# Second norm, router, ranks and id scatters done tile by tile inside attention, expert weights loaded as laid out on the host

**Trace summary.** One profiled execution on the slowest core, in us unless ns is written; L12 is line 12 of the kernel. 1 busy time (PEld: TensorE's weight loads), 2 busy tenths in 40 slices (PEclk: granted clock), 3 DMA queues, 4 the chain that ended last, 5 costly groups with the idle time before them and its releaser, 6 DMA issues. The chain is left out here.

```text
span 2557.7 us, 41209 instructions
## 1 busy us (share of the span) xinstructions
PE 2015.2 (79%) x12275; PEld 1708.8 (67%) x12276; DVE 1600.7 (63%) x3169; ACT 1170.5 (46%) x2671; POOL 1143.9 (45%) x1154
## 2 busy tenths in 40 slices
PE   4699999999999999999999999997213148999100
PEld 3588888878888887888888888885213137777100
DVE  3577778776777877777787777765633333444455
ACT  1356556555565655656565556653000024444000
POOL 0624335443343543434355334351256446555576
PEclk8799999999999999999999999999555559999655
DMA  7222111221211212112122121211201155556344
GB/s 290 66 63 71 26 63 33 79 83 26 67 37 60 79 34 75 39 58 67 25 71 83 25 63 31 66 34 44 86 25 33 23 106 154 161 159 153 116 126 125
DMA packets 140234, 193.54 MB, mean 76 GB/s; under 512 B 50947, under 2 KB 103715, under 8 KB 135206
## 3 DMA queue, kind: packets, MB, share of 16 engines
q1 hardware_dynamic: 100390, 132.63, 18.3%
q0 software_dynamic: 17920, 37.84, 5.8%
q10 hardware_dynamic: 21760, 20.98, 2.4%
HBM read 104.79 MB, written 44.64 MB: 58 GB/s over the span
## 5 line engine op out<-in xcount | busy, mean ns | idle before, releaser
L552 ACT ACTIVATE probs<-s_ps,negmax 128x896 f32<-128x896 f32 (+7 forms) x512 | 380.1, 743 | 264.2 <-DVE negmax L609 261.2
L697 POOL TENSOR_TENSOR swapped<-swapped,sin_sb 128x512 f32<-128x512 f32 x160 | 205.9, 1287 | 613.5 <-DMA swapped<-raw 602.4
L615 DVE TENSOR_TENSOR pt<-ring,pt 128x512 fp32r<-128x512 f32 x576 | 388.6, 685 | 136.6 <-ACT pt L560 133.5
L560 ACT CAST pt<-ring 128x512 fp32r<-128x512 f32 x576 | 333.2, 588 | 196.9 <-PE ring L474 113.1
L609 DVE TENSOR_REDUCE negmax<-s_ps 128x1 f32<-128x896 f32 (+7 forms) x512 | 380.1, 750 | 54.5 <-PE s_ps L465 52.0
L474 PE MATMUL ring<-ident_sb,probs 128*128 128x128 f32 x2304 | 331.1, 274 | 6.2 <-DVE pt L615 3.0
L412 PE MATMUL s_ps<-kbuf,qbuf 128*128 128x512 f32 (+3 forms) x768 | 291.3, 379 | 15.9 <-POOL qbuf L710 15.9
L474 PEld LDWEIGHTS ring<-ident_sb,probs 128*128 128x128 f32 x2304 | 267.5, 140 | 45.2 <-DVE ysum L642 5.9
L414 PE MATMUL s_ps<-kbuf,qbuf 128*128 128x512 f32 (+3 forms) x768 | 267.0, 348 | 0.0
L413 PE MATMUL s_ps<-kbuf,qbuf 128*128 128x512 f32 (+3 forms) x768 | 265.8, 346 | 0.0
L412 PE MATMUL o_ps<-pt,vbuf 128*128 128x512 f32 x576 | 255.5, 444 | 7.1 <-DVE pt L615 6.3
(11 more groups left out here) (201 smaller groups left out, 4519.2 us busy)
## 6 DMA issues: line engine op xcount, KB each, us to landing
swapped<-raw SPq DMA_DIRECT2D x320, 128.0 KB, 2.3
wbuf<-wsplit SPq DMA_DIRECT2D x15, 1536.0 KB, 7.0
ydram<-y ACTq DMA_DIRECT2D x80, 256.0 KB, 2.5
wobuf<-wosplit SPq DMA_DIRECT2D x15, 1024.0 KB, 9.0
xacc<-in_L_attn_x_dram SPq DMA_DIRECT2D x8, 512.0 KB, 4.0
x<-xacc SPq DMA_DIRECT2D x8, 512.0 KB, 2.9
x_all<-x SPq DMA_DIRECT2D x4, 1024.0 KB, 9.5
h<-work SPq DMA_DIRECT2D x4, 1024.0 KB, 6.1
```

What stands on the lines that cost most here:

```text
L552: act.activation(turned_from(n, h, 0, w), scored(s, 0, w), ACT.Exp, bias=negmax[:, s % 8:s % 8 + 1], scale=1.0, accum_out=lsum[:, n % 4, h ...
L560: act.copy(pt[:, a % 2, 0, :], bank("turn", n, j)).then_inc(pthi_done, 1)
L615: dve.tensor_tensor(pt[:, a % 2, 1, :], bank("turn", n, j), f32(pt[:, a % 2, 0, :]), ALU.subtract).then_inc(pt_emptied, 1)
L697: pool.tensor_tensor(swapped[:, r % 2, :], swapped[:, r % 2, :], sin_sb[:, c * CW:(c + 1) * CW], ALU.mult).then_inc(sin_done, 1)
```

**Starting point.**

| what | value |
|---|---|
| median of 3 runs | 2540.26 us (2538.68 to 2553.3) |
| profiled execution: its own time / its span | 2559.49 us / 2557.7 us |
| PE / DVE / ACT / POOL busy | 2015.2 / 1600.7 / 1170.5 / 1143.9 us (79 / 63 / 46 / 45%) |
| mean granted TensorE clock | 0.887 of full |
| HBM read / written | 104.79 / 44.64 MB |

**Reference program.**

```python
h = _layernorm(x) * (1 + ca) + sa
x = x + ga * attention(h, Wq, Wk, Wv, Wo, head_scale)   # rotary, causal, 16 heads on 4 kv heads
h = _layernorm(x) * (1 + cb) + sb
logits = h @ router_w.T
rw, sel = top_k(softmax(logits), 4); rw = rw / sum(rw)
for e in range(32):
    w_tok = sum(where(sel == e, rw, 0))
    acc += w_tok * ((silu(h @ gate_w[e].T) * (h @ up_w[e].T)) @ down_w[e].T)
x = x + gb * acc
```

**Patch.**

`route_tokens` is gone. Its work per token tile becomes jobs of the attention plan (kinds `again`, `mod`, `stats2`, `rstd2`, `norm2`, `store h`, `turn h`, `copy h`, `logits`, `top`, `hot`, `weigh`, `weights`, `rank`, `slots`, `scatter`). The ranks run on over all tiles, tile after tile, with a running sum. The tables of tiles are computed at the end of attention, and the final positions in `combine`, one batch at a time. The host hands the gate, up, down and router weights over already transposed, and their loads go straight to their places: one half of gate and up into attention's plain buffers once the last rotation is done, the other half into the buffer of the probabilities once the last transpose is done, down at the start of `experts`. To make room, `xacc`, `z` and `hf` go from two buffers to one; attention's input rows are read a second time for the residual (`again`), and x1 is made in `ysum`.

```diff
 # jobs(): keys are places in time; the fourth argument is the length in units of 10 ns
-            add("SP", ("load", b, c), key, 350, [later(b >= 2, "store", b - 2, c)], 100)
+            add("SP", ("load", b, c), key, 350, [later(b, "center", b - 1, c * CH + CH - 1)], 100)
...
+        for t in range(T):
+            n, at = (b + 1) * NTILE - T + t, b * T + t
+            key, lazy = BEGIN[n + 1] + 300, BEGIN[n + 1] + 1500
+            add("SP", ("again", b, t), BEGIN[n] - 1000, 30, [later(at >= 2, "add", n - 2 if t >= 2 else n - 2 - NTILE + T)], 180)
+            add("DVE", ("stats2", b, t), key, 55, [("add", n), later(at >= 2, "norm2", *two)])
+            add("POOL", ("rstd2", b, t), key, 160, [("stats2", b, t)])
+            add("DVE", ("norm2", b, t), key, 80, [("rstd2", b, t), ("mod", b), later(at >= 2, "store h", *two), later(at >= 2, "turn h", *two)])
+            add("SP", ("store h", b, t), key, 30, [("norm2", b, t)], 180)
+            add("PE", ("turn h", b, t), lazy, 24, [("norm2", b, t), later(at, "logits", *one)])
+            add("ACT", ("copy h", b, t), lazy, 30, [("turn h", b, t)])
+            add("PE", ("logits", b, t), lazy, 60, [("copy h", b, t), later(at, "weights", *one), later(at, "slots", *one)])
+            add("DVE", ("top", b, t), lazy, 90, [("logits", b, t)])
+            add("DVE", ("hot", b, t), lazy, 80, [("top", b, t)])
+            add("ACT", ("weigh", b, t), lazy, 30, [("top", b, t)])
+            add("DVE", ("weights", b, t), lazy, 30, [("weigh", b, t)])
+            add("PE", ("rank", b, t), lazy, 20, [("hot", b, t)])
+            add("DVE", ("slots", b, t), lazy, 110, [("rank", b, t)])
+            for j in range(TOPK):
+                add("POOL", ("scatter", b, t, j), lazy, 126, [("slots", b, t)])
+
+    for k in range(WPIECES):
+        add("ACT", ("experts", k), BEGIN[TILES], 10, [("rot low", PROJ[-1], UNITS - 1)])
 # plan(): these kinds fill a bank of the ring of three
+FILLING = ("turn z", "turn h", "logits", "rank", "turn", "out", "project")
 # attention, TensorE
+            def fill_rank(b, t):
...
+                pe.matmul(into, ones[:], runsum[:], start=True, stop=False)
+                pe.matmul(into, tri_sb[:], mask[:], start=False, stop=True).then_inc(rank_filled, 1)
 # attention, ScalarE
+            def load_experts(k):
+                n = GU // WPIECES
+                if k == 0:
+                    act.wait_ge(rot_done, (G + 1) * UNITS)
+                    act.wait_ge(z_done, B * T)
+                act.dma_start(room_plain[:, k * n:(k + 1) * n], gu[1, :, k * n:(k + 1) * n]).then_inc(experts_loaded, 16)
+            act.wait_ge(pt_filled, pt_index(TILES, 0))
+            for k in range(WPIECES):
+                act.dma_start(room_probs[:, k * n:(k + 1) * n], gu[0, :, k * n:(k + 1) * n]).then_inc(experts_loaded, 16)
+            act.wait_ge(experts_loaded, 16 * 2 * WPIECES)
 # attention, VectorE: top 4 (one of six new functions)
+            def find_top(b, t):
+                at = b * T + t
+                dve.wait_ge(logits_filled, at + 1)
+                dve.tensor_copy(logits[:], bank("logits", b, t)[:, 0:E]).then_inc(top_steps, 1)
+                dve.wait_ge(top_steps, 4 * at + 1)
+                dve.max(top[:], logits[:]).then_inc(top_steps, 1)
+                dve.wait_ge(top_steps, 4 * at + 2)
+                dve.max_index(top_at[:], top[:], logits[:]).then_inc(top_steps, 1)
+                dve.tensor_scalar(diff[:], top[:, 0:TOPK], top[:, 0:1], None, ALU.subtract).then_inc(top_steps, 1)
 # attention, GpSimd
+            def scatter(b, t, j):
+                at = b * T + t
+                pool.wait_ge(slot_steps, 5 * at + 4)
+                pool.sem_inc(scatter_go, 1)
+                pool.indirect_dma_start(idtab, bass.IndirectOffsetOnAxis(ap=slot_all[:, at, j:j + 1], axis=0),
+                                        tok[:, at:at + 1], None).then_inc(scattered, 16)
...
+            pool.wait_ge(scattered, 16 * B * T * TOPK)
-def route_tokens(nc, banks, gw, uw, dw, wgu, wd, x1, x_all, rows_dram, rw, idtab, h2, tri, iota_e, ebase, tokens, ident_sb,
-                 w4_all, hot_all, rank_all, totals, iota_m, etab, offtab, pos_all):
...
 # experts
+            pe.wait_ge(weights_loaded, 16)
...
+            act.dma_start(wd[0:FI].rearrange("p e d -> p (e d)"), dn).then_inc(weights_loaded, 16)
 # combine, VectorE: before the first gather, then once a batch for the next one
+            def place_batch(b):
...
+            place_batch(0)
             for u in range(CU):
                 positions(u, u)
             with dve.Fori(0, B) as b:
+                place_batch(b + 1)
+                dve.wait_ge(x1_loaded, b * 16 + 16)
```

More of the change, by code:

```diff
@@ L30 @@
 ONE = 1
+E, TOPK, FI = 32, 4, 96
+NTOK = B * N
+NSLOT_TILES = NTOK * TOPK // P + E
+PACK, EBITS = 4, 5
+ID_TILES = NTOK * E // P
+PLACE_STEPS = 15
+WPIECES = 4
+GU = E * 2 * FI
+FU = 8
+LU = 2 * FU
+STORE_LAG = 4
 PROJ = ["K", "V", "Q0", "Q1", "Q2", "Q3"]
@@ L153, in jobs @@
-            add("DVE", ("shift", b, t), key, 64, [("turn z", b, t), later(at >= 2, *hf_free)])
+            add("DVE", ("center", b, t), key, 32, [("rstd", b, t // CH), later(at, *z_free)])
+            add("PE", ("turn z", b, t), key, 24, [("center", b, t), later(at, *hf_free), ht_free])
+            add("DVE", ("shift", b, t), key, 64, [("turn z", b, t), later(at, *hf_free)])
             add("ACT", ("shift high", b, t), key, 31, [("shift", b, t), ht_free])
             add("POOL", ("shift low", b, t), key, 70, [("shift high", b, t)])
-        for c in range(T // CH):
-            n = (b + 1) * NTILE - T + (c + 1) * CH - 1
-            add("SP", ("store", b, c), BEGIN[n + 1] + 1000, 300, [("add", n)], 50)
+        add("SP", ("mod", b), BEGIN[tile(T // 2)] - 500, 90, [later(b, "norm2", b - 1, T - 1)], 150)
@@ L200, in emptied @@
         return [("shift", *which)]
+    if kind == "turn h":
+        return [("copy h", *which)]
+    if kind == "logits":
+        return [("top", *which)]
+    if kind == "rank":
+        return [("slots", *which)]
     if kind == "turn":
@@ L220, in plan @@
                 what, key, took, needs, landing = queue[at[e][kind]]
-                if e == "PE" and kind in ("turn z", "turn", "out", "project") and len(fills) >= NRING:
+                if e == "PE" and kind in FILLING and len(fills) >= NRING:
                     needs = needs + emptied(fills[-NRING])
@@ L332, in attention @@
         olo_done = sem("olo_done")
-        gate_go = sem("gate_go")
         gated = sem("gated")
         acc_done = sem("acc_done")
+        totals_filled = sem("totals_filled")
+        place_steps = sem("place_steps")
+        columns_turned = sem("columns_turned")
+        tables_done = sem("tables_done")
+        experts_loaded = sem("experts_loaded")
+        spare = room_probs[:, GU:]
+        each = lambda k, n=1: spare[:, k * E:(k + n) * E]
+        totals, padded, ntiles, ones_e, upto, first = (each(k) for k in range(6))
+        padded_i = each(6, 2).bitcast(mybir.dt.int32).rearrange("p (o e) -> p o e", o=2)
+        passed, skipped = (each(k, 2).rearrange("p (o e) -> p o e", o=2) for k in (8, 10))
+        tile_of = each(12)[:, 0:8].rearrange("p (k m) -> p k m", m=2)
+        columns_of = each(13)[:, 0:4]
+        rows_of = spare[0:1, 14 * E:14 * E + 4 * P]
+        packed = spare[0:1, 14 * E + 4 * P:14 * E + 4 * P + NSLOT_TILES].rearrange("p (k w) -> p k w", k=PACK)
         def wqkv(half, k, col, width):
@@ L423, in bank_free @@
                     pe.wait_ge(zt_emptied, which[0] * T + which[1] + 1)
+                elif kind == "turn h":
+                    pe.wait_ge(h_copied, which[0] * T + which[1] + 1)
+                elif kind == "logits":
+                    pe.wait_ge(top_steps, 4 * (which[0] * T + which[1]) + 1)
+                elif kind == "rank":
+                    pe.wait_ge(slot_steps, 5 * (which[0] * T + which[1]) + 1)
                 elif kind == "turn":
@@ L503, in turn_z, with turn_h, fill_logits @@
                 for k in range(KD):
-                    last = pe.transpose(bank("turn z", b, t)[:, k * P:(k + 1) * P], z[:, t % 2, k * P:(k + 1) * P], ident_sb[:])
+                    last = pe.transpose(bank("turn z", b, t)[:, k * P:(k + 1) * P], z[:, k * P:(k + 1) * P], ident_sb[:])
                 last.then_inc(zt_filled, 1)
+            def turn_h(b, t):
+                at = b * T + t
+                pe.wait_ge(norm_steps, 2 * (at + 1))
+                bank_free("turn h", b, t)
+                for k in range(KD):
+                    last = pe.transpose(bank("turn h", b, t)[:, k * P:(k + 1) * P], hrow[:, t % 2, k * P:(k + 1) * P], ident_sb[:])
+                last.then_inc(h_turned, 1)
+            def fill_logits(b, t):
+                pe.wait_ge(h_copied, b * T + t + 1)
+                bank_free("logits", b, t)
+                for k in range(KD):
+                    last = pe.matmul(bank("logits", b, t)[:, 0:E], hcol[:, k, :], rwt[:, k, :], start=(k == 0), stop=(k == KD - 1))
```

(77 more changed lines are left out.)

694 lines of the change are left out of this document (286 added, 408 removed).

**Effect.** The edit saved 5.6% of the run time.

The change makes the kernel faster: 2402.14 us (2399.8 to 2406.79, 4 runs) against 2544.46 us (2538.68 to 2553.3, 4 runs), a ratio of 0.944 with a 95% interval of 0.9406 to 0.9475. That is 142 us less, where 220 were forecast. The median of before is now of four runs; of the first three it was 2540.26.

What follows compares the result with a forecast made beforehand. Attention was taken as bound by TensorE, the stretch behind it chiefly by GpSimd's scatters. Stretch saved, work and stalls inside attention, and smaller terms gave 2540 - 287 + 57 + 10 = 2320 us, range 2278 to 2378.

Steps and rivals of the forecast that it cites:

- What bounds the stretch that goes: Between attention and first expert transpose, 337 us: GpSimd issuing 128 scatters, about 144 us busy, then TensorE waiting for weights.
- What comes back behind attention: Behind attention: last tile about 15 us, tables 10, barriers 5, down weights 15 to 20; about 50, so 287 saved.
- What comes back inside attention: Inside attention: the moved work adds 57 us, TensorE's products and transposes together with stalls.
- TensorE's own work: Inside attention: transposes, router and rank products add about 27 us at full clock, where TensorE has no slack.
- The sizing of the stalls: Inside attention: TensorE stalls from VectorE's bunched steps and three more ring fills a tile, put at 30 us.
- 140 us of VectorE work: Inside attention: about 4.5 us a tile, bunched into each batch's last eight tiles, about 30 of some 106 us free.
- GpSimd's scatters fit: Inside attention: scatters of 1.13 us each fit, since GpSimd is busy 37 of 100 us.
- The smaller terms: Combine's positions cost about 6 us before its first gather; more constants and the cleared table cost preparation about 4.
- The way to a slower kernel: Over ten microseconds' TensorE stall in each of 32 routed tiles, 320 us, gives about 2590 us; chance of slower 0.02.
- The base: Whole kernel: the sum started from 2540 us and subtracted 287 us for the stretch between attention and experts.

**Why the prediction was wrong.**

The cause of the gain, stated outright: a stretch of 337 us between attention and the experts, in which the second norm, the router and four rounds of scatters ran by themselves with TensorE mostly idle at the half clock, shrank to 42 us, and the work that moved into attention gave back 128 of these 295 us, 50 to 80 of the 128 by way of VectorE, which was busy 43 of 45 us where the new steps land and let TensorE wait.

- **What bounds the stretch that goes.** The prediction said GpSimd's issue of 128 scatters, batch after batch, with the transposes of the expert weights second. This held for the larger part: from the first scatter to the last were 242 of the 337 us, and the 68 ahead of them were the first batch's norm and router. With the weights laid out alone the stretch shrank by 13 us only. With the scatters put behind attention's loop, while all the rest stayed changed, the stretch behind attention was 209 us and the kernel took 2555.68 us (one run), all of its gain lost. So of the 295 us some 167 went with the scatters' row, and some 128 with the norm, the router and the weights.
- **What comes back behind attention.** 50 us were forecast and 42 measured, the last tile's router and tables among them and then the down weights, which landed in 17.1 us (15 to 20 forecast); TensorE waited for the first gather, and that for its ids, a transfer of 0.5 KB that was there only a microsecond after the weights. VectorE finished the last tile's slots 9 us after the last add began and the tables 7 us later.
- **What comes back inside attention: this is the step that failed.** The prediction put 57 us on it, 27 for TensorE's own work and 30 for its stalls. The growth was 128. In the windows over the four batches TensorE's busy time grew by 60 us, and its idle time by 66. Three things make this up. The router's four groups on TensorE have 43.0 us of busy time (13.0 transposes, 18.5 products, 5.9 and 5.6 ranks), where halving the time measured at the half clock had given 27 (its 14 us for the ranks are in the trace, 4.4 + 4.9 + 4.9). The idle time is 66 where 30 were put. And some 17 us of busy time are in products that were there before, for which the prediction had no term.
- **The term that was missing.** Where TensorE waits at the turn of a batch, its granted clock now falls to the half: 41 us in nine short stretches of attention, against 7 us before. TensorE was busy 39 of these 41 us, against 7 of 7, so that the half clock would cost it some 16 us more than before (an estimate: half the difference), about the 17 that are found. A run that adds the norm and only the router's VectorE steps shows the same without one added product: the clock over attention is 0.98, and TensorE's busy time 24 us longer than with the norm alone (1521.4 against 1497.4). With the VectorE steps cut and the products left in, the clock stays at 1.00. No run holds the clock and keeps the stalls, so the share of the clock is read from the traces and not tried by itself.
- **The sizing of the stalls.** The prediction had the means to see it: 140 us of VectorE work, bunched into the last eight tiles of each batch, in which it has 30 us of slack. That is 35 us a batch on 30 of slack, next to the next batch's own first norm, which falls into a part of that time; it then put 30 us on all four batches together. In the trace the work lands in the last four tiles of a batch and the first five of the next, VectorE is busy 43 of 45 us there, and TensorE waits; 28.5 of the 30 us by which the first batch grows lie in these tiles. The norm's own share, two passes and the statistics, fits into the slack: with the norm alone attention ended 2 us later than before. It is the router's steps that overfill it: with only these added, and nothing on TensorE, attention ended 80 us later than with the norm alone; with the same steps cut to four small ones, and TensorE's work left in, 50 us earlier than with all of them (none of these with scatters in the loop). So of the 111 us that the router costs without its scatters VectorE's steps, with what they do to the clock, are 50 to 80, and TensorE's products, ring fills and the fixed order 31 to 61: the two overlap, and no run parts TensorE's work from the order.
- **Why VectorE's work was longer than counted.** The new steps have 190 us of busy time, not 140. Some 39 of these are waits inside instructions (44 us over all of VectorE's steps in attention), so that without them the steps have 151 and the count was nearly right. A difference of 128x4 takes 0.21 us at the median and up to 1.11; here, from the two timelines, it starts at 499.00 while GpSimd works on 128x512 from 498.34 to 499.64, and ends at 499.66:

```profile
498.34 1.30 POOL L1023 TENSOR_TENSOR kbuf<-rot,kbuf 128x512 fp32r<-128x512 f32 x1
```

```profile
499.00 0.66 DVE L898 TENSOR_SCALAR diff<-top 128x4 f32<-128x4 f32 x1
```

  Of the 77 steps up to the end of attention that took over 0.1 us more than the median of their group, 72 began inside a GpSimd instruction on tensors, and four of the other five within 0.03 us of one's start; reductions, maxima, statistics, reciprocals and steps that read PSUM were never lengthened so, though 77 of the new ones began inside one of its instructions on 128x512. The Trainium skill, "SBUF — State Buffer", section "SBUF: two separate sides", has this as an exclusive lock on the port pair that VectorE and GpSimd share: a GpSimd instruction takes it, or a VectorE instruction in a two-port mode or with two SBUF inputs, and whichever starts first keeps it to its end. The trace agrees: in the case shown VectorE's step ends 0.02 us after GpSimd's. What the waits cost in time was not tried by itself.
- **GpSimd's scatters fit.** So it was said, and nearly so it was: issued behind attention's loop instead, they let attention end 15 us earlier.
- **The smaller terms.** The forecast had 6 us for the combine's positions and 4 for more preparation. The combine's positions and the rest behind the first expert cost 7 us; the preparation cost under 2, read at the fifth tile (151.26 against 149.67 us).
- **The way to a slower kernel.** The forecast said that ten microseconds of stall in each of the 32 routed tiles would make it slower, at about 2590 us; with 320 in place of 57 its own sum gives 2583. Measured were 4 us a tile (128 over 32), work and stalls together.
- **The base.** The sum took 287 us off a median of 2540 with rows of an execution that had taken 2559. The three stages of the two traces differ by 160 us, the medians by 142; some 17 us of the miss are this. The kernel before with only the weights laid out reached its last add 8 us earlier than that profiled execution; where the rest of the difference between executions lies is not shown.

**What to carry to other kernels.**

Work that is moved from a stage of its own into a stage that runs on another engine has to be counted against the slack of every engine in the very tiles where it lands, not against the slack of the stage: VectorE had 26% to spare over a batch, and with the new steps none where they landed (43 of 45 us busy). Stalls of TensorE can cost twice: where they came, its granted clock also fell to the half at times. Count small steps with the instructions that share a port with them, and do not halve what short products took at the half clock: here transposes and router products kept 31.5 of their 40.0 us. When a stage of waits is taken away, measure what is left by moving one part back out: here moving the scatters alone showed at once that they cost 167 us outside and 15 inside.

**What the runs showed of the hardware that was not expected.**

Indirect scatters of single words can hold up the other transfers. With ids going to places spread by the experts, 128 scatters of 128 words cost attention 15 us; with each scatter going to 128 neighbouring words of 4 bytes, transfers of 128 KB that land in 2.3 us otherwise kept GpSimd waiting 14 times for 18 to 24 us, with a set of four scatters issued shortly before, and attention ended 359 us later than after the change, though VectorE had less to do. With the scatters left out and the rest equal none of these waits was over 15 us (626.8 us in all on that line against 872.9), and attention ended at 1840.69 in place of 2264.40. Whether the neighbouring places alone do it, or their step of 16 KB from one of the four to the next, was not tried apart.

The granted clock can fall inside a stretch of nearly steady work of TensorE: at the turn of a batch, after 13.80 us of which TensorE was busy 11.02, it stood at 0.50 for 6.80 us. Over attention it was 1.00 with the norm alone and 0.98 with the router's VectorE steps added, which give TensorE nothing to do.
